# Blank rows written from ScalarE's queue, an earlier second window of sums, and one destination comparison per quad

### Which function is being tuned?

```python
h = jnp.maximum(_layernorm(x), 0.0)                 # 6250 nodes x 128
for i in range(3):                                  # first network, 206250 edges sorted by dst
    msg = relu(h[src] + edge_attr_128)
    aggr = segment_sum(msg, dst, 6250)
    h = relu(bn((h + aggr) @ W1[i] + b1[i]))
    h = bn(h @ W2[i] + b2[i]);  h = relu(h) if i != 2 else h
x = x + h
# second network (not touched): attention over the same edges, softmax by dst, projection, layer norm
```

### What was edited?

Three things are changed. The blank rows are sent by ScalarE's queue, two at the start and then one at its third quad (q == 2), and no longer by SyncE's queue after the loads of the other pair. TensorE sums the second gathered group of the pair after quad 10 instead of 11, and VectorE adds it at quad 11 instead of 12. The destination one-hots of a quad are made by one comparison of 128x544, with the row of numbers in PSUM and the destinations broadcast, instead of four comparisons of 128x136 with a scalar operand.

```diff
+        iotap = nps[:, 3, 2 * P:2 * P + SW]
 @block.sync
-                    def fill(n, nh, par):
-                        sp.dma_start(slots_d[bass.ds(n * SPAN, SLOTS), :]...,
-                                     blank[:, :].unsqueeze(1).to_broadcast([P, 10, RB // 10])
-                                     ).then_inc(s_fill[par], 16)
 first_layer(m, mh, par):
                             old_edges(m - 1)
-                        if not (isinstance(m, int) and m + 2 >= M):
-                            fill(m + 2, mh + 1, par)
 l == 0:
-                        sp.wait_ge(s_io, 13)
-                        fill(0, 0, 0)
-                        fill(1, 0, 1)
 @block.vector, sum_quad(m, mh, par, q)
-                        for t in range(n):
-                            nc.vector.tensor_scalar(edst[:, i, t, :], iotaw[:, :],
-                                                    slotted[:, par, q * QT + t, D:D + 1], None, ALU.is_equal)
+                        nc.vector.tensor_tensor(edst[:, i, 0:n, :], iotap.unsqueeze(1).to_broadcast([P, n, SW]),
+                                                slotted[:, par, q * QT:q * QT + n, D:D + 1].to_broadcast([P, n, SW]),
+                                                ALU.is_equal)
 iteration(m, mh, par)
-                            if q == 12:
+                            if q == 11:
                                 add_window(m - 1, 1)
+                    nc.vector.tensor_copy(iotap, iotaw[:, :])
 @block.scalar
+                    def fill(n, par):
+                        a.dma_start(slots_d[bass.ds(n * SPAN, SLOTS), :]...,
+                                    blank[:, :].unsqueeze(1).to_broadcast([P, 10, RB // 10])
+                                    ).then_inc(s_fill[par], 16)
 iteration(m, mh, par), after relu_quad(q) and select(q + 2)
+                            if l == 0 and q == 2 and not (isinstance(m, int) and m + 2 >= M):
+                                fill(m + 2, par)
 l == 0:
+                        a.wait_ge(s_io, 13)
+                        fill(0, 0)
+                        fill(1, 1)
 @block.tensor, iteration(m, mh, par)
-                            if not begin and q == 11:
+                            if not begin and q == 10:
                                 window(m - 1, 1)
```

More of the change, by code:

```diff
@@ L624, in _ @@
                 def _(sp):
-                    def fill(n, nh, par):
-                        sp.dma_start(slots_d[bass.ds(n * SPAN, SLOTS), :].rearrange("(p t) f -> p (t f)", t=TILES
-                                                                                   ).rearrange("p (a b) -> p a b", a=10),
-                                     blank[:, :].unsqueeze(1).to_broadcast([P, 10, RB // 10])
-                                     ).then_inc(s_fill[par], 16)
                     def edges(n, j):
@@ L915, in _ @@
                 def _(a):
+                    def fill(n, par):
+                        a.dma_start(slots_d[bass.ds(n * SPAN, SLOTS), :].rearrange("(p t) f -> p (t f)", t=TILES
+                                                                                  ).rearrange("p (a b) -> p a b", a=10),
+                                    blank[:, :].unsqueeze(1).to_broadcast([P, 10, RB // 10])
+                                    ).then_inc(s_fill[par], 16)
                     def relu_quad(m, par, q):
```

### Where does the old version spend its time?

How to read it: one execution, slowest core, us unless ns; L and a number is a source line. 1 busy time by engine, 2 the same in 40 slices (tenths; PEclk the granted TensorE clock), 3 DMA queues, 4 the chain that set the end, 5 groups by cost and what they waited for, 6 DMA issues and landing times. The chain is left out here.

```text
span 7357.8 us, 135268 instructions
## 1 busy us (share of the span) xinstructions
PE 5466.1 (74%) x46539; PEld 4918.1 (67%) x46540; DVE 4335.7 (59%) x12424; ACT 2997.7 (41%) x5016; POOL 4351.2 (59%) x4309
## 2 busy tenths in 40 slices
PE   2555565555555699999799999787878788888876
PEld 1454454554544588888698888676767677777774
DVE  5564564655655577777777777724444444444444
ACT  2343343443433688888788888600000000000000
POOL 3777677677677344444245444217777777777750
PEclk8777776777777799999899999957777777767765
DMA  7556555455565344554355444213233333333221
GB/s 162 191 183 203 180 184 203 165 201 195 168 203 185 130 174 179 179 179 179 124 181 178 176 175 175 100 42 85 79 79 79 84 80 79 79 82 82 79 52 35
DMA packets 577785, 1024.35 MB, mean 139 GB/s; under 512 B 203796, under 2 KB 400914, under 8 KB 564198
## 3 DMA queue, kind: packets, MB, share of 16 engines
q1 hardware_dynamic: 413618, 722.87, 28.7%
q0 software_dynamic: 137216, 285.72, 13.7%
q10 hardware_dynamic: 26676, 12.92, 0.6%
HBM read 806.56 MB, written 214.59 MB: 139 GB/s over the span
## 5 line engine op out<-in xcount | busy, mean ns | idle before, releaser
L728 POOL DMA_INDIRECT work<-table,idx x1584 | 1513.7, 956 | 1308.7 <-DVE idx L849 700.0
L1505 POOL DMA_INDIRECT work<-table,idx x1616 | 1676.2, 1037 | 754.4 <-issue 508.5
L1049 PE MATMUL wps<-work 128*128 128x136 f32 x10404 | 1646.4, 305 | 433.7 <-ACT work L919 427.2
L818 DVE TENSOR_SCALAR work<-iotaw,ring 128x136 f32<-128x136 f32 x5202 | 1204.3, 293 | 1263.2 <-PE wps L1049 1121.9
L1049 PEld LDWEIGHTS wps<-work 128*128 128x128 f32 x10404 | 1416.8, 205 | 497.1 <-ACT work L919 372.9
L718 POOL DMA_INDIRECT slots_d<-xden x1088 | 1143.6, 1051 | 551.0 <-issue 312.8
L919 ACT ACTIVATE work<-work 128x512 f32<-128x512 f32 (+1 forms) x1326 | 815.7, 615 | 1167.7 <-DVE work L821 1166.1
L1038 PE MATMUL nps<-zall,work 128*128 128x128 bf16 (+1 forms) x15606 | 1169.6, 228 | 45.6 <-ACT work L928 3.3
L1038 PEld LDWEIGHTS nps<-zall,work 128*128 128x128 bf16 x15606 | 997.4, 102 | 152.5 <-ACT work L928 122.0
L1022 PE MATMUL tps<-identb,work 128*128 128x128 bf16 x5202 | 533.7, 228 | 610.2 <-ACT work L936 598.9
L928 ACT ACTIVATE work<-work,onec 128x512 bf16<-128x512 bf16 (+1 forms) x1326 | 946.4, 714 | 43.1
(11 more groups left out here) (262 smaller groups left out, 5204.7 us busy)
## 6 DMA issues: line engine op xcount, KB each, us to landing
ring<-slots_d SPq DMA_DIRECT2D x102, 3315.0 KB, 12.1
slots_d<-xden SPq DMA_DIRECT2D x34, 3315.0 KB
work<-in_edge_attr SPq DMA_DIRECT2D x195, 512.0 KB
xden<-in_edge_attr SPq DMA_DIRECT2D x136, 512.0 KB
work<-in_edge_attr SPq DMA_DIRECT2D x201, 256.0 KB
work<-table,idx POOLq DMA_INDIRECT x3200
slots_d<-xden POOLq DMA_INDIRECT x1088
table<-ring ACTq DMA_DIRECT2D x36, 256.0 KB
```

The costliest lines, as they stand in the source:

```text
L728: nc.gpsimd.indirect_dma_start(gx[:, s, j * D:(j + 1) * D], None, table, bass.IndirectOffsetOnAxis(ap=idx[:, s, j:j + 1], axis=0),).then_i ...
L818: nc.vector.tensor_scalar(edst[:, i, t, :], iotaw[:, :], slotted[:, par, q * QT + t, D:D + 1], None, ALU.is_equal)
L1049: last = nc.tensor.matmul(wps[par][:, 0:SW], emsg[:, i, t * D:(t + 1) * D], edst[:, i, t, :], start=(q == 0 and t == 0), stop=(q == QUADS ...
L1505: nc.gpsimd.indirect_dma_start(gx[:, s, j * DH:(j + 1) * DH], None, table2, bass.IndirectOffsetOnAxis(ap=idx[:, s, j:j + 1], axis=0)).then ...
```

### How long did it take before?

| what | value |
|---|---|
| time, median of 3 (lowest, highest) | 7364.61 us (7359.3, 7366.98) |
| profiled execution: time / span | 7359.57 us / 7357.8 us |
| busy: PE, DVE, ACT, POOL | 74%, 59%, 41%, 59% |
| first layer, 200 to 2440 us: PE, DVE, ACT, POOL busy | 1229, 1247, 877, 1580 us of 2240, granted clock 0.74 |
| second layer, 2700 to 3520 us: the same | 768, 638, 689, 406 us of 820, granted clock 1.00 |
| third layer, 3760 to 4580 us: the same | 766, 641, 689, 402 us of 820, granted clock 1.00 |
| GpSimd's scatters (L718), first layer | x1088, 1051 ns each, 0.30 us between two |
| GpSimd's gathers of rows (L728) | x1584, 956 ns each, 0.30 us between two |
| blank rows, 3315.0 KB each | x34, sent by SyncE's queue |

### What did the forecast say?

The prediction took GpSimd's 61 us a supergroup to bound the first layer and TensorE to set the later layers' pace; 7365 less 190 saved plus 60 lost gave 7235 us, range 7120 to 7360.

### What happened to the run time?

The edit cost 1.1% of the run time.

The changed kernel takes 7446.15 us (median of 4, 7433.18 to 7448.33) against 7365.8 us before; the ratio is 1.0106 with a 95% interval of 1.0093 to 1.0118. It is slower, by 1.1%. The profiled execution has a span of 7431.4 us, against 7357.8 us before.

A forecast was written before the change was run, and what follows sets the result against it.

The forecast's parts named there:

- gains of the first layer: First layer: two supergroups fall from 139 us to 126 to 128 us; over 16 pairs 190 us saved.
- a loss of the later layers: Second and third layer: TensorE waits 1.8 us for the ReLU, counted as 1 us in 66 supergroups, 60 us lost.
- the shorter comparison and other waits: Second and third layer: these absorb part of TensorE's 1.8 us wait, leaving 1 us a supergroup.
- the window, the stall and the comparison: First layer: window 3.6 us and its addition about 1 us, half of a 7.2 us stall, comparison about 2 us.
- The bound: First layer: GpSimd holds each supergroup at 61 us, from 48 calls of about 1.27 us.
- strongest way to a slower kernel: First layer: blank rows delay edge rows, ScalarE held 6 us, no gain; later layers lose 1.8 us; about 7440 us; slower 0.13.
- The stall of 7.2 us: First layer's loop restart, every second supergroup: VectorE stands while blank rows fill the DMA engines; sending them later returns about half.
- The comparison itself: VectorE's comparison of a quad: from 0.89 us to an estimated 0.73 us, about 2 us in eleven quads.

### Why was the prediction wrong?

The prediction was a faster kernel, 7365 - 190 + 60 = 7235 us. The kernel takes 7446 us, 1.1% more than before. Of the 211 us between, 108 us are gains of the first layer that did not come, 80 us a loss of the later layers that was priced too low, 15 us lie outside the layers' loops, and some 7 us are the difference between the profiled executions and the medians. **The main cause of the slower kernel is the second window of sums, which TensorE now reaches at quad 10, before the ReLU that feeds it is done: put back alone, it takes the changed kernel from 7446 to 7260 us.**

**The later layers: seen, and priced at less than half.** This is the step that turned the sign. The prediction read from the trace that TensorE, the engine that sets the pace, would stand 1.8 us for the ReLU. It stands 1.86 us:

```profile
3091.00 2.69 PE L1069 MATMUL nps<-work 128*128 128x64 f32 x16 [1.86 <-ACT work L947]
```

It then took the loss down to 1 us a supergroup (four groups of 1024 edges, 34 of them in a layer), 60 us, because the shorter comparison and other waits would absorb the rest. Measured is 70.0 + 70.5 = 140.5 us, 2.1 us a supergroup. Two things were missed, and both show against the kernel that has the comparison but not the moved window. A supergroup of the second layer there, and one with both (stretch, length, busy time of PE, PEld, DVE, ACT and POOL, granted clock, DMA share and GB/s):

```profile
2760.85:2791.22 30.37, 28.80 (x340) 27.47 (x339) 21.81 (x38) 25.81 (x43) 15.65 (x17) 1.00 0.50 181
2760.09:2793.69 33.60, 30.23 (x340) 29.00 (x339) 21.98 (x38) 25.83 (x44) 15.64 (x17) 0.95 0.46 163
```

As means over 29 supergroups of the second layer TensorE's idle time went from 1.5 to 3.4 us: nothing absorbed the wait. And its busy time went from 28.7 to 29.8 us for the same matmuls, as the granted clock fell from 1.00 to 0.95 in two supergroups of three; the prediction had no term for the clock. The shorter comparison gives these layers some 20 us each when it is made alone; beside it, the moved window costs them 92 and 87 us. When the additions and the ReLU of that group were moved one quad earlier as well, the wait and the low clock were gone, and each layer took 977.1 us instead of 1076.0 and 1077.1 us. The wait is thus the cause, not the place of the window.

**The first layer: 82 us gained and not 190.** The prediction took the window, the stall and the comparison off two supergroups until GpSimd held them at 126 to 128 us, and gave the moved blank rows no cost. About 44 us of the missing 108 us are the bound, and 65 us the blank rows.

- The bound was set too low. The prediction gave GpSimd 48 calls of about 1.27 us, 61 us a supergroup, which is the length of a typical call. The means of the kernel before (1.051 us a scatter, 0.956 us a gather, 0.30 us of gap) would have given 63.3 us for 32 scatters and 16 gathers. With the comparison alone the means make 64.3 us, and a supergroup takes 64.8 us, 1.3 us more than the 63.5 us of the forecast. The difference between typical and mean is a few long calls. In the trace of the changed kernel a scatter of 3.10 us begins at 1518.01, while VectorE's scan of 3.41 us, begun at 1516.92, is running, and so it is at all 32 scatters of this layer that take over 2.5 us. The "GPSIMD Engine Reference" of the Trainium skill (Specifications) has GpSimd's way to SBUF shared with VectorE, with contention where a VectorE instruction has two SBUF inputs. The scan has two, and the overlap agrees; no run took the scan away, so contention as the cause of the long calls is not shown.
- The comparison alone reaches this bound: the first layer takes 2127.7 us, 146 us less than before, and not the 190 us of all parts together. The moved window, which takes 99 us off that layer when it is made alone, takes nothing more off it (2127.2 us with both).
- The moved blank rows take 49 us off the layer alone and cost it 65 us beside the comparison (2193.1 against 2127.7 us). They leave before the edge rows that ScalarE copies for the next scatters; these are copied some 3 us later than without them, and GpSimd waits for them. The prediction named this collision as its strongest way to a slower kernel, with ScalarE held for 6 us a supergroup. ScalarE does wait 5.3 to 8.3 us, but the supergroup becomes only 2 us longer. The 7440 us which the prediction gave for that way lie near the measured 7446 us by luck: the first layer did gain, and the terms named there, nothing gained and 1.8 us lost in 66 supergroups, add up to 7484 us.

**The stall of 7.2 us: half of its cause.** At each restart of the first layer's loop VectorE stood for it. The prediction laid it to blank rows in the DMA engines and gave back half. The stall is gone altogether, and two parts of the change each end it alone. With the wide comparison the code is no longer fetched at the restart (2 packets of the instruction queue in 1800 us instead of 65). With the blank rows moved alone it is still fetched, but in free DMA engines, and no wait above 1 us is left at the restart. Both stand against the kernel before, where the DMA engines were full during the stall. The prediction did not see that fewer instructions could end it.

**The comparison itself** was priced well: 0.73 us a quad forecast, 0.712 us measured, where the four took 0.89 us.

**Not explained in full:** about 15 us of the loss lie outside the three layers' loops. Of these, 6 us are in the piece between the second and the third layer, which took 106.8 us before and 112.9 us after. It took 111.5 to 113.8 us in every kernel with the moved window and its late input, and 104.9 to 107.8 us in the others, so it belongs to the window. The part after the last conversion took 2680.9 us before and 2691.2 us after, and between 2682.9 and 2699.1 us in the other kernels, with no clear order by what they changed; its cause stays open.

### What carries over to other kernels?

- Before a piece of work is moved forward in the queue of the busiest engine, read when its last input is made, and move the maker too. Here the wait on that engine cost its whole length, 1.9 us, and the lower clock behind it 1.1 us more.
- Gains in one loop are not added up: find the next bound from the means of a whole stage, not from typical calls, and give the sum no more than the way to that bound. Here one of three parts took all of it, and beside it the other two only cost.
- A stall on "issue" at a loop's restart is worth a look at the instruction queue: here 38 instructions fewer per supergroup ended it.

### What did the runs show of the hardware?

- One instruction of 128x544 instead of four of 128x136 ended a code fetch at each restart of the loop: 65 packets of the instruction queue in 1800 us became 2, and the first layer's supergroups went from some 66 and 74 us in turn to 64.2 to 66.4 us.
- At that restart VectorE stood 7.2 us while 3.3 MB of blank rows kept the DMA engines full, and less than 1 us with a DMA share of 0.20, the packets of the instruction queue being there in both.
- A wait of 1.86 us in TensorE, in a stretch where it was otherwise busy at full clock, was followed by matmuls of the same shape at 2.13 us for eight instead of 1.15 us, at a granted clock of 0.50. When the wait was gone, so were the low clocks.
